# A six-layer decoder on 8 cores: gates by Tanh instead of Silu, with new instruction orders, banks and dummy products

### What is the reference?

```python
def _L0_attn_ref(input_states, W_in, conv_kernel, conv_bias, W_x, W_dt, b_dt, W_out, A_log, D):
    proj = jnp.einsum('blh,he->bel', input_states, W_in)
    hidden, gate = jnp.split(proj, 2, axis=1)
    x = lax.conv_general_dilated(hidden, conv_kernel, ...)[..., :l]
    hidden = jax.nn.silu(x + conv_bias[None, :, None])
    ...
    dt, Bm, Cm = jnp.split(ssm_p, [TR, TR + N], axis=-1)
    dts = jax.nn.softplus(jnp.einsum('blr,re->ble', dt, W_dt) + b_dt)
    ...
    def step(state, inp):
        a, bu, c = inp
        state = a * state + bu
        y = jnp.einsum('ben,bn->be', state.astype(dtype), c)
        return (state, y)
    ...
    y = (scan_out + hidden * D[None, :, None]) * jax.nn.silu(gate)
    return jnp.einsum('bel,eh->blh', y, W_out)

x = _layernorm(x + _L0_attn_ref(x, ...))    # state-space mixer, 512 channels, 16 states
x = _layernorm(x + _L0_xattn_ref(x, ctx_512, ...))   # attention to the context
x = _layernorm(x + _L0_ffn_ref(x, ...))     # 8 experts of 176 and a shared one of 352, top 2
x = _layernorm(x + _L1_attn_ref(x, ...))    # gated linear recurrence
x = _layernorm(x + _L1_xattn_ref(ctx_512, x, ...))   # adjacency, top k of 256
x = _layernorm(x + _L1_ffn_ref(x, ...))     # 8 experts of 128 and a shared one of 256, top 2
```

### What does the change do?

The gate was `silu(g)`, one Silu on ScalarE that left it in `sg`. Now ScalarE writes `tanh(g/2)`, and VectorE makes `(tanh(g/2) + 1) * g`, which is twice `silu(g)`. C and the skip's diagonal are halved in return. The load of the rows and of `w_out` (part ROWS) is issued behind the transfer of B of HIST. The orders of four engines, the banks and the dummy products are new. Dummy products ahead of the input's transposes in the last FFN (`x5T`) go from 9 to 14; two ahead of `logit1` and two ahead of the OWN recurrence's input (`hgrn`) go.

```diff
--- before.py
+++ after.py
@@ -116,53 +116,51 @@
 
 ORDER = {
     "pe": [
-        "pppppppq0apqpqaassqasssaaeesaqassaeeqsgsaeessseeseeeesssesaaaes0sse00es0ess0gseeseeesaa0s0000s00esa0",
-        "0eesa0s0aaes0sees1e0es0a010011001a010010001110a11111ea11a1111111111101p1a1a110001e11a011111111111111",
+        "ppppqaqppppqpqqssssassseesese0esseesgesaseesseseeassgs0asse00aease100e0ess0seaasee0es0eeaasa0ae00as0",
+        "sseea0aes0aaqsaea0s0s00010110010110a0010a00a1111101ea11ae1111111111011a11p1100011a1111110e1111111111",
         "1111111",
     ],
     "dve": [
-        "pppspppepqpqpqpsqssesaesessqeeqsseessseesseeseasesese0s0ses00see0ess0s0ase0e0s0see0see000ses0ss0aeee",
-        "see100001aa000111aa011011aa01ga1ag11011s1a1a10011aaa011a11a0110a011aa11101aa10a1a00111a1111111111111",
+        "pppppspqqpepppssssesseeseaeqqsaseeqsqeseaessseeasesegesss0s0seese00s0s0s0eese00es0eses0s000sees0ees0",
+        "eseg0e1aa0a010110a010a101010101aaa01a0a1101a1110a1a110111a111a011aaa1a10saaa1110010a1111111111111111",
         "1111111",
     ],
     "act": [
-        "pppqppsqppapqppaasqsssessaeseqqeeeseesssess0esessseesgese1es0s0eaass0ae0seseaas0sea00a0esg0aeeas0000",
-        "aaesse0ssee0es00000011a00a110e1001aa0a01101111110111111111a1111a11a100aa1e001101111se1111a11111111a1",
-        "0111111",
+        "ppqpppqppsapqppqssqssesseeseeseseseaqseess0sseseesasgseasees0se00ss1ee0sa0seges00esa0eea0ses00ease0a",
+        "s0e0ses0a00a00100110001ea1110010a100s11011111111a0a11111a1a1111100110011aa0a111a1111e111111a111a1a11",
+        "1a11aae",
     ],
     "pool": [
-        "epspsspspsssaspsse0eesep0asssesssssaes1ssesasapa0s0s0ea0ese0ses0sees10a0ssq0ass11e01ea110g01e0ae010a",
-        "a0111g1p00q1a1a11q010ee0e0110e000a1a10a10e10a11ee1011a1ee1q0001011spa1111a11a111qeqa1111111aa1111aee",
-        "e01p11e",
+        "saassesspsasaasass00sss1peaeesssseesspessaaespspsspaqsas00sp01g0seasss00e0000sss1000aa1e0pqa01e11100",
+        "0a0ee01ae0eee11e0e0a1aea1p1a1qe1aee1q11a11e001e0q10e010110111a01pa0e111a11111111se1111e011e111e11111",
+        "1ga010q",
     ],
 }
-BANK = [int(c) for c in "501754512062102111210100121020174625742310447613657317256346331607712621045062164"]
+BANK = [int(c) for c in "726105476252012111022002002230427647543721075475362030747641202502516227643761241"]
 
 
 
 WARM = {
-    ('cT', 0): 6,
-    ('cT', 1): 1,
-    ('hgrn', 1): 2,
-    ('hid0', 0): 16,
-    ('hid1', 0): 5,
-    ('hid3', 1): 2,
-    ('logit1', 1): 2,
-    ('scan', 0, 1): 2,
-    ('scan', 0, 11): 5,
-    ('scan', 0, 15): 3,
-    ('scan', 0, 2): 7,
-    ('scan', 0, 5): 3,
-    ('scan', 0, 8): 2,
-    ('scan', 1, 2): 1,
-    ('scan', 1, 7): 2,
-    ('scan', 1, 8): 1,
-    ('sim', 0): 3,
-    ('ss', 1): 8,
-    ('x1T', 0): 5,
-    ('x5T', 1): 9,
-    ('yT', 0): 2,
-    ('yT', 1): 1,
+    ('G0_0', 0): 2,
+    ('G0_0', 1): 1,
+    ('T0_2', 0): 2,
+    ('cT', 0): 10,
+    ('cT', 1): 4,
+    ('dt', 0): 3,
+    ('hid0', 0): 17,
+    ('hid1', 0): 3,
+    ('scan', 0, 10): 2,
+    ('scan', 0, 11): 2,
+    ('scan', 0, 12): 5,
+    ('scan', 0, 2): 1,
+    ('scan', 0, 4): 3,
+    ('scan', 1, 1): 1,
+    ('scan', 1, 3): 4,
+    ('scan', 1, 6): 2,
+    ('sim', 0): 5,
+    ('ss', 1): 7,
+    ('x5T', 1): 14,
+    ('z', 1): 1,
 }
 
 
@@ -384,7 +382,7 @@
             b_stored o_first_ready sq_ready q_ready out_done dsc_ready ths_ready
             dve_link pool_link""".split()
         s = {n: sem(n) for n in names}
-        per_unit = """yg_ready var_ready rstd_ready rows_ready att_max att_exp half_ready nmx_ready exr_ready gate0_tanh gate1_tanh
+        per_unit = """gate_tanh yg_ready var_ready rstd_ready rows_ready att_max att_exp half_ready nmx_ready exr_ready gate0_tanh gate1_tanh
             hig_tanh o_ready""".split()
         su = {n: [sem(f"{n}{u}") for u in UNITS] for n in per_unit}
 
@@ -480,9 +478,10 @@
                     src = b_dram[u, i * n:(i + 1) * n, :].partition_broadcast(P)
                     sp.dma_start(b_rows[:, u, i * n:(i + 1) * n, :], src).then_inc(b_loaded[u][i], 16)
 
-            load_parts(range(0, FFN0))
-            for u in UNITS:
-                spread_b(u)
+            load_parts(range(0, ROWS))
+            spread_b(HIST)
+            load_parts((ROWS,))
+            spread_b(OWN)
             load_parts(range(FFN0, FFN1))
             sp.wait_ge(s["h_full"], 2 * N)
             load_parts((FFN1,))
@@ -513,7 +512,7 @@
                 gp.memset(h_tok[0][u][:, F0.total:F0.k_tiles * P], 0.0)
             pool.wait_ge(loaded[IDENT], part_size[IDENT])
             for t in range(ET):
-                last = gp.tensor_scalar(skip_diag[:, t, :], ident[:, :], skip[:, t:t + 1], None, ALU.mult)
+                last = gp.tensor_scalar(skip_diag[:, t, :], ident[:, :], skip[:, t:t + 1], 0.5, ALU.mult, ALU.mult)
             last.then_inc(s["consts_ready"], 1)
             pool.wait_ge(s["consts_ready"], 1)
             for stage, u, k in pool_order:
@@ -839,7 +838,8 @@
                                  scale=cw[:, t, KC - 1:KC], bias=cb[:, t:t + 1])
                     last.then_inc(s["conv0"], 1)
                 if stage == "gate":
-                    evacuate("gate", u, sg[:, u], func=ACT.Silu)
+                    act.wait_ge(*full("gate", u))
+                    A(sg[:, u], work_bank("gate", u)[:, :], ACT.Tanh, scale=0.5).then_inc(su["gate_tanh"][u], 1)
                 if stage == "pre" and k == 0:
                     lo, hi = columns(u)
                     for i in HID[u]:
@@ -861,7 +861,7 @@
                 if stage == "pre" and k == 3:
                     act.wait_ge(s["exp_ready"], u + 1)
                     A(za[:, u], za[:, u], ACT.Ln, bias=1.0).then_inc(s["sp_ready"], 1)
-                    evacuate("cT", u, c_cols[:, u], work_bank("cT", u)[:, N:2 * N])
+                    evacuate("cT", u, c_cols[:, u], work_bank("cT", u)[:, N:2 * N], scale=0.5)
                 if stage == "adj" and k == 0:
                     evacuate("qk", 0, qk[:, :], work_bank("qk", 0)[0:C, :])
                 if stage == "adj" and k == 1:
@@ -1149,6 +1149,11 @@
                             dve.wait_ge(s["acc_done"], sum_at[u, n])
                             dve.wait_ge(s["hc_used"], hc_at[u, ACT_STATES[u][-1]])
                             V.tensor_tensor(acc[:, u], acc[:, u], y_bank[:, :], ALU.add).then_inc(s["acc_done"], 1)
+                if stage == "gate":
+
+                    dve.wait_ge(su["gate_tanh"][u], 1)
+                    release(V.scalar_tensor_tensor(out=sg[:, u], in0=sg[:, u], scalar=1.0, in1=work_bank("gate", u)[:, :],
+                                                   op0=ALU.add, op1=ALU.mult), "gate", u)
                 if stage == "out" and k == 2:
                     dve.wait_ge(s["acc_done"], last_sum[u])
                     dve.wait_ge(*read("gate", u))
```

### What did one profiled run look like?

How to read it: one execution, slowest core, us unless ns; L and a number is a source line. 1 busy time by engine, 2 the same in 40 slices (tenths; PEclk the granted TensorE clock), 3 DMA queues, 4 the chain that set the end, 5 groups by cost and what they waited for, 6 DMA issues and landing times.

```text
span 166.9 us, 2544 instructions; the slowest of 8 cores (162.9 to 166.9 us)
## 1 busy us (share of the span) xinstructions
PE 147.8 (89%) x792; PEld 109.2 (65%) x792; DVE 124.2 (74%) x296; ACT 89.4 (54%) x231; POOL 57.5 (34%) x100
## 2 busy tenths in 40 slices
PE   7978999899797899769899999999998888699980
PEld 7976978575644776356456768756687788544860
DVE  0059146969999999997999997989999997515513
ACT  3055958899999999989784431233312230111300
POOL 1004169893998645969520011100002102100001
PEclk9999999999999999999999999999999999759996
DMA  3695252899999300000000899300000000000000
GB/s 110 144 285 228 97 156 40 219 213 277 323 308 313 121 10 0 0 0 2 2 0 4 179 341 319 106 0 4 2 0 0 0 0 4 0 0 0 0 0 31
DMA packets 8414, 16.02 MB, mean 96 GB/s; under 512 B 1009, under 2 KB 4945, under 8 KB 8018
## 3 DMA queue, kind: packets, MB, share of 16 engines
q1 hardware_dynamic: 8402, 15.87, 32.0%
HBM read 15.72 MB, written 0.15 MB: 95 GB/s over the span
## 4 chain that ended last, share of the span: by engine, by line
PE 32%; DVE 26%; issue 18%; ACT 10%; POOL 7%; DMA 4%; SPq 1%; DVEq 0%; POOLq 0%; ACTq 0%
DVE scan_space L1131 9%; PE work L603 7%; POOL scan_space L549 5%; PE h_bank L603 4%; PE y_bank L603 4%; PE h_bank L574 4%; DMA channel<-in_channel 4%; PE dA L644 4%; ACT dA L891 3%; DVE acc L1146 2%; PE y_bank L747 2%; PE dA L603 2%; DVE bst L951 2%; POOL roots L505 1%; PE h_bank L740 1%
## 5 line engine op out<-in xcount | busy, mean ns | idle before, releaser
L549 POOL TENSOR_TENSOR scan_space<-du,scan_space 128x512 f32<-128x512 f32 x32 | 40.6, 1272 | 6.5 <-DVE du L1081 5.0
L1131 DVE TENSOR_TENSOR_SCAN scan_space<-dA,scan_space 128x512 f32<-128x512 f32 x32 | 38.1, 1212 | 5.3 <-ACT dA L891 5.2
L891 ACT ACTIVATE dA<-dts,a_neg 128x127 f32<-128x127 f32 x128 | 39.0, 355 | 2.5 <-DVE scan_space L1131 2.2
L505 POOL TENSOR_TENSOR roots<-variances,mhalf 128x1 f32<-128x1 f32 x11 | 6.1, 553 | 69.6 <-DVE variances L964 60.3
L574 PEld LDWEIGHTS h_bank<-ident,scan_space 128*128 128x128 f32 x128 | 14.7, 141 | 13.0 <-issue 9.2
L574 PE MATMUL h_bank<-ident,scan_space 128*128 128x128 f32 x128 | 19.5, 276 | 2.5 <-DVE scan_space L1131 1.7
L747 PE MATMUL y_bank<-hc,ident 128*128 128x512 f32 x32 | 16.3, 596 | 0.9 <-ACT hc L902 0.9
L1146 DVE SCALAR_TENSOR_TENSOR acc<-h_bank,c_cols,acc 128x512 f32<-128x512 f32 x14 | 10.3, 735 | 1.6 <-PE h_bank L574 1.3
L902 ACT ACTIVATE hc<-h_bank,c_cols 128x512 f32<-128x512 f32 x16 | 10.6, 671 | 0.0
L585 PE MATMUL work<-warmth 128*128 128x128 f32 x68 | 9.4, 280 | 0.0
L1060 DVE SCALAR_TENSOR_TENSOR cv<-h_bank,channel,cv 128x127 f32<-128x127 f32 (+2 forms) x6 | 1.6, 339 | 10.2 <-ACT cv L838 10.2
(11 more groups left out here) (263 smaller groups left out, 290.0 us busy)
## 6 DMA issues: line engine op xcount, KB each, us to landing
scan_space<-b_dram SPq DMA_DIRECT2D x8, 256.0 KB, 5.5
wu<-in_wu SPq DMA_DIRECT2D x5, 352.0 KB, 8.8
wd<-in_wd SPq DMA_DIRECT2D x4, 384.0 KB, 12.3
wg<-in_wg SPq DMA_DIRECT2D x4, 352.0 KB, 8.7
scan_space<-in_wg SPq DMA_DIRECT2D x1, 1280.0 KB, 6.8
scan_space<-in_wu SPq DMA_DIRECT2D x1, 1280.0 KB, 10.6
scan_space<-in_wd SPq DMA_DIRECT2D x1, 1280.0 KB, 14.1
w_in<-in_w_in SPq DMA_DIRECT2D x2, 256.0 KB, 3.8
```

What stands on the lines that cost most here:

```text
L505: gp.tensor_tensor(root_at(roots, stage, k, u), source, mhalf[:, :], ALU.pow).then_inc(su["rstd_ready"][u], 1)
L549: gp.tensor_tensor(tile, du[:, u], b_rows[:, u, k:k + 1, :].to_broadcast([P, ET, P]), ALU.mult).then_inc(s["dbu_ready"], 1)
L891: last = A(dA[i % DA_RING][:, t, 1:P], dts[:, u, t, 1:P], ACT.Exp, scale=a_neg[:, t, k:k + 1])
L1131: V.tensor_tensor_scan(st[:, i % ST_RING].rearrange("p t l -> p (t l)"), dA[i % DA_RING].rearrange("p t l -> p (t l)"), dbu[:, i % DBU_RIN ...
```

### How fast was the old version?

| | before |
|---|---|
| time, median of 3 runs | 168.6 us (167.4 to 169.0) |
| time of the profiled execution | 168.66 us |
| span of the profiled core (4), the slowest | 166.9 us |
| spans of the cores 0 to 7 | 164.8, 164.6, 163.4, 165.6, 166.9, 164.9, 163.6, 162.9 us |
| their mean granted clock | 0.990, 0.999, 0.997, 0.990, 0.972, 0.986, 1.000, 0.997 |
| busy: PE, DVE, ACT, POOL | 147.8, 124.2, 89.4, 57.5 us |
| table loads of ScalarE from 50 to 76 us | 4, of 1.28 us each |
| Tanh of the adjacency, at 58.85 and 58.94 us | between Exp instructions, no table load |
| VectorE's longest wait for decays | 2.2 us, before the first scan |
| TensorE's pause before the transposes of the last FFN's input | 1.88 us, to 143.22 us |

### What was expected?

VectorE was taken as having least room between 50 and 90 us, TensorE behind it, the chain serial from about 133 us. 168.6 - 0.3 (gates, orders) - 2.0 (tail) = 166.3 us; 163.8 to 169.2 us in 8 of 10 cases.

### Faster or slower?

The edit saved 2.6% of the run time.

The kernel after takes 164.0 us (median; 163.7 to 164.5 but for one execution of 167.0 us), the kernel before 168.9 us. The ratio is 0.974, with a 95% interval of 0.971 to 0.978: 4.9 us less by the medians.

The account below looks back on a forecast made before the run.

Parts of the forecast that it names:

- The term of the tail: Last gate's wide products on the slowest core: 2.0 of the 2.7 us lost to the low granted clock come back.
- little of the loads' 3.8 us lies on the path: ScalarE around the two gates: three loads go, 3.8 us less there, but VectorE hardly waits while they run.
- at most the 2.0 us of idle time can come back: VectorE between 50 and 90 us: all its waits together leave 2.0 us, the most that removed loads can return.
- -0.3 us for all of this part: Gates with the new orders: fewer table loads against VectorE's two added operations, counted as 0.3 us less in total.
- the two new operations cost 1.5 us: VectorE at the gates: two new 128x512 operations reading a bank, 0.75 us each like one state's sum, add 1.5 us.
- of the four table loads around the gates one remains, three go: ScalarE at the two gates: Tanh runs between Exp without a load, so three loads of 1.28 us go, 3.8 us.
- five more dummy products cut TensorE's pause from 1.9 to 0.7 us, and with the clock kept up that brings 2.0 us: TensorE's tail: five more dummies add 1.2 us, end before the rows are ready, and save 2.0 us of low-clock time.
- the rows' load is worth 0 us: Load of the rows: moved to where nobody waits for the transfer of B, so it changes the time by 0 us.

### Why was the prediction right, and where its sum was wrong?

The prediction said 166.3 us with a range of 163.8 to 169.2 us, and faster by over 1% as the likeliest outcome. The kernel took 164.0 us, 2.6% less, 0.2 us above the low end of the range. The direction held, but that it stayed in the range is in part luck: most of the gain came from the scan stage (from the first scan to the product with the gate of OWN, the unit whose rows the core returns), for which the prediction had given 0.3 us and where 3.6 us were won. The term of the tail was 2.0 us and measured 1.5.

**The main cause: two parts of the change that shorten the scan stage only together.** With the Tanh gates alone the kernel took as long as before (ratio 1.001); with the new orders, banks, loads and dummy products but Silu gates it took 0.997 of it; with both 0.974. OWN's product with the gate started at 91.9 us before, at 92.1 and 92.2 us with either part alone, and at 88.3 us with both. The new orders pack VectorE's work between the first scan and OWN's product with the gate: it was busy 61.76 of 67.65 us before and 62.26 of 64.38 us after. Such a packing needs ScalarE to deliver without a hole. With the three table loads put back it does not: VectorE then waited 2.34 us for one Exp of ScalarE behind two loads of 1.28 us, and OWN's product started at 92.2 instead of 88.3 us. Without the multiplication by g, but with no load put back either, it started at 88.0 us, so the loads are the cause of that, not the new operations. A part of the 4.2 us between these two came through TensorE: it paused 2.2 us behind the loads, and on seven of eight cores its granted clock then fell to 0.50. Between HIST's product (that of the other unit) and OWN's, most of these cores needed 37.9 us and the core whose clock stayed up 36.6, where it took 34.6 us without the loads.

**Step "little of the loads' 3.8 us lies on the path": right for the old orders, wrong for the new.** In the old orders, Tanh for Silu with no new work for VectorE at all left the time as it was (ratio 1.001). The 0.8 us that VectorE had waited behind a load was lost again at once, in a small operation that ended only with GpSimd's product. In the new orders three loads put back, with the multiplication by g taken out, cost 3.9 us at OWN's product.

**Step "at most the 2.0 us of idle time can come back": this is the step that failed.** The bound was taken from 50 to 90 us only. From the first scan, at 24.3 us, VectorE was idle 5.9 us, and 4.0 of those lay ahead of 55 us. The prediction gave the new orders no term of their own beside -0.3 us for all of this part, and that figure is not worked out either: its terms, 2.0 us back and 1.5 us more, leave -0.5. The stage from the first scan to OWN's product became 3.3 us shorter, and it starts 0.3 us sooner.

**Step "the two new operations cost 1.5 us": too high.** They take 1.36 us of VectorE, but leaving them out of the kernel after brought OWN's product only 0.4 us forward. An engine that is busy 97% of a stage still waits in places, and an operation put there costs less than its duration.

**Step "of the four table loads around the gates one remains, three go": right.** The trace after has one there, at 48.68 us. The Trainium skill, ScalarE: Activation LUTs, section "What ACT_TABLE_LOAD costs", gives 1,283 ns for the load, as the 1.28 us here, and 2.66 us for a switch with its drain. The second part is not seen here, as these rows of ScalarE before show:

```profile
50.26 0.67 ACT L902 ACTIVATE hc<-h_bank,c_cols 128x512 f32<-128x512 f32 x1
50.95 1.28 ACT L797 ACT_TABLE_LOAD   x1
52.24 0.60 ACT L797 ACTIVATE sg<-work 128x512 f32<-128x512 f32 x1
```

An activation ran until 50.93 us, the load from 50.95, and the next activation started at 52.24 us. The measurement decides: 1.3 us a switch.

**Step "five more dummy products cut TensorE's pause from 1.9 to 0.7 us, and with the clock kept up that brings 2.0 us": the pause came as computed and the gain nearly, the way to it is shown only in part.** The pause became 0.69 us, and the slowest core's last part, from the transposes of the last FFN's input to the last row, 1.48 us shorter (19.46 for 20.94 us). With nine dummies put back alone the pause was 1.80 us and the kernel took 165.4 instead of 164.0 us, so the five dummies are worth about 1.3 us. But they do not hold the clock. Behind the transposes the granted clock fell to 0.50 on four of eight cores in the trace before and on four in the trace after; over all eight traces it did so on 15 of 32 cores with nine dummies and on 9 of 32 with 14. What differs between before and after is the longest fall: 6.8 us, which cost 3.2 us against the 17.76 us of the cores at the full clock, became 3.4 us, which cost 1.7. The nine dummies alone did not bring the long fall back. The worst core of that run (21.11 us) had a fall of 3.4 us and, on top, a granted clock of 0.81 from about 149 us on, which four cores of a kernel with 14 dummies showed as well. So why the longest fall became shorter stays open.

Two readings under this step were off. The low clock cost the slowest core of before 3.2 us and not 2.7, since it also delayed the start of the wide products by 0.4 us. And four cores kept the full clock there, not two.

**Step "the rows' load is worth 0 us": right.** With the load alone moved back to its old place the kernel took 163.7 us, against 164.0.

By measured terms: 3.6 us up to the end of the OWN scan, 1.5 us in the tail of the slowest core, and 0.6 us given back and returned in between.

What stays open: the new orders of four engines, the banks and the dummy products of the scan stage were not taken apart, so no single move can be named for the 1.3 us ahead of HIST's product or for the 1.9 us between the two products. Nor is it shown that no order could make the stage shorter with Silu gates; only this one was run with them. In the trace before, ScalarE ran three operations of OWN's softplus back to back from 35.14 us, and VectorE waited 1.25 us just then; after, one of them stands at 38.40 us and two at 25.14 us, and VectorE does not wait near 38 us. It waits 1.12 us at 27.56 us, behind the two, but 1.54 us at 27.05 us before. That this move is the cause is argued, not shown.

### What carries over to other kernels?

Where engines run fixed orders, the worth of a removed cost cannot be read from the old schedule alone, and the worth of a new schedule not from the old costs: count the idle time of the fullest engine over the whole stage that the change can reach, and take that as a first estimate of what both together can bring. When such a change is tested in parts, test each part alone and both; here two parts that each moved the end of the scan by 0.2 or 0.3 us the wrong way moved it 3.6 us forward together. In a serial tail, try dummy products in TensorE's pause that end before the data is there (1.3 us here), and judge them by the slowest core. Before a longer time is put down to one fall of the clock, read the clock of that core over the whole tail: here two different losses had added up.

### What did the runs show of the hardware?

A small VectorE operation can last as long as a GpSimd operation that runs beside it. The one on `sc` (a tensor and two per-partition scalars, all in SBUF, eight elements) took 1.30, 0.81 and 0.52 us in three runs. Each time, and on all eight cores of the three runs, it ended within 0.04 us of GpSimd's product of 128x512 (in the run with Tanh gates alone 78.81 + 0.81 = 79.62 us beside 78.32 + 1.27 = 79.59 us). In the kernel after it starts 0.18 us ahead of the product and takes 0.29 us; there the copy of two elements behind it met the product and took 0.95 us instead of the 0.17 us of before, to 77.70 us beside 76.40 + 1.27 = 77.67 us. The long scans, which read their decays from a bank, kept 1.2 us beside the same products. The Trainium skill, SBUF — State Buffer, section "Who interferes with whom", says that VectorE and GpSimd share a second pair of ports as an exclusive lock, that the loser is held until the other's instruction is over, and that a VectorE operation with at most one input in SBUF, outside its two-port modes, does not take part. The rows agree with both if the operation on `sc`, with one tensor as its input, ran in a two-port mode, which no row shows. So a profile can count waiting as busy time: a gain ahead of such an operation is lost in it without any idle time to be seen.
